# An eight-core two-layer attention and mixture kernel: q and k projected once per four heads, distances made on chip, loads in parts

## The chip, the cores and the metric

The kernel runs on the 8 cores of one Trainium2 chip, each core on its own 256 tokens, without any exchange between them. The metric is the device time in microseconds of the slowest core, over one execution. Engines of a core: TensorE (PE, with its weight loads PEld), VectorE (DVE), ScalarE (ACT), GpSimd (POOL) and SyncE (SP), which only issues DMAs here. Each runs its own list of instructions in order and waits on semaphores.

## What is computed

Two layers, each an attention and a mixture of experts, with scale, shift and gate columns that come from a conditioning vector c (one per core and layer). The change touches the first attention. Cut to what matters:

```python
qkv = (x_normed_modulated @ w_qkv).reshape(B, L, 3, H, D)        # L=256 here, H=16, D=64, x has 128 channels
q, k = rope(q), rope(k)               # x*cos + rotate_half(x)*sin; rotate_half = concat(-x2, x1), halves of 32
scores = einsum('bhid,bhjd->bhij', q, k) / sqrt(D)
kerple = -softplus(log_p) * log1p(softplus(log_a) * abs(i - j))   # per head
hdn = gelu(concat([scores, kerple], over heads) @ w1 + b1)        # for every (i, j): 32 -> 32
scores = scores + kerple + hdn @ w2 + b2                          # 32 -> 16
out = softmax(causal(scores)) @ v @ w_o
```

## The kernel before

Everything of a core stays in SBUF: activations are channels x tokens, 128 x 256, in two halves h of 128 tokens. All matrices are float32, which TensorE runs as two records per product in the profile. The heads' MLP works on units of 8 queries (L515 transposes a unit's scores so that heads and queries lie on partitions; L543 is the hidden product, L559 the logits).

The first attention before the change, in TensorE's order:

- Norm and modulation. SyncE loads `own` (x, c, head columns, identity and a matrix of 1/128, 259 KB) first (L1337), then `w_qk` in four parts of 512 KB (L1340), `mlp_w` (L1341) and `w_v` (L1342). ScalarE's queue issues `wmod` of layer 0 (384 KB, L1413), the rope tables (L1415), `dist` (756 KB: distances, shifted distances and the causal mask, L1417) and `wmod` of layer 1 (L1418). TensorE forms the means (L156), variances (L169), and the modulation columns (`setup.pe`, L1264, in three parts: one part is needed at once, parts 1 and 2 later).
- First half: for each of 8 pairs c of heads four products (L424): q and k, each once plain and once with its halves swapped in the weights, so that VectorE can multiply by cos and by signed sin (`dve_rope`, L437, two instructions of 256 columns) and GpSimd add the two (`pool_rope`, L442). Two pairs later come the pair's scores over 64 channels (`pe_score`, L455), which ScalarE copies to SBUF (L469). Between them stand the modulation products of parts 1 and 2, and `keep_warm` fillers (L132).
- Low steps: `STEPS_LOW` = 6 steps of four or two units: hidden (L543), the next transposes (L515), a projection of the second half (L424), logits of the step before (L559). The hidden product takes its input from `ta` and `tb`: score rows copied from PSUM (L525 on ScalarE, L530 on VectorE), and rows of the distance table. The latter are laid by DMA from SBUF to SBUF, `sp_windows` (L397): for each unit a window of the table `mix_tab`, shifted by 8 columns; two DMAs of 512 KB for the low units and two of 1024 KB for the high ones. They wait on the table, which ScalarE makes with Ln from `dist` (L362) and VectorE scales (L378); the add table is done later (L381, L384).
- Then the value products (L483, copied by VectorE, L488), the second half's scores, copied by ScalarE for even and by VectorE for odd pairs (L469, L475), and the softmax of the low units (L589 Exp, L601 weights, one of four units of a group by GpSimd).
- High steps: one unit each, 16 of them, with the transposes of probabilities (L625) between; at the ninth the first half's heads (L663), its output product (L677, weights `w_o`) and the norm of the next stage.

SyncE's queue, in order, behind the windows: `gate_w`, the last rows of the first experts' weights, a wait for all three modulation parts (`setup.done`, since `wmod` lies where the weights go), the first experts' weights (four DMAs of 960 KB, L1348), a wait for the four value products (`w_o` is loaded over `w_v`), `w_o` (L1351), the second attention's weights, and, after the last hidden product, the second experts' (4 x 2 MB).

PSUM has 8 banks: 0 and 1 hold projections and values, 2, 5 and 4 the steps' transposes and logits (each also half of a score pair), 6 and 7 the hidden products (6 also of a pair), 3 the norm's.

## Time and profile before

| | us |
|---|---|
| median of 3 runs | 253.91 (253.18 to 253.99) |
| the profiled execution | 253.76 |
| its span, slowest core (2) | 251.7 |
| spans of the cores | 247.2 to 251.7 |
| TensorE busy / weight loads | 235.7 (94%) / 205.3 |
| VectorE, ScalarE, GpSimd busy | 149.7, 127.8, 70.5 |

The page's slices of core 2, 6.3 us each: busy tenths of TensorE, its granted clock in tenths of full speed, and the busy share of the DMA engines:

```profile
PE   6999699788999999999999999999899999999995
...
PEclk9999769999999999999999999999999999999999
DMA  7999999800800005999700000000000000000000
```

Times in a timeline are from the start of the core's own span. "idle before <- X" is the time for which the engine did nothing, and what ended it; "issue" is time for which the profile shows no reason. A stretch's row gives its limits, its length, then busy time and instructions of PE, PEld, DVE, ACT and POOL, then the granted clock (1.00 is 2.4 GHz, 0.50 is 1.2 GHz), the share of the DMA engines and GB/s. A granted clock of 1.000 for a core means that it never fell.

### The profile page before, as it was taken

To read this page: it belongs to the slowest core of one execution; us is meant where nothing else is said; L and a number is where in the kernel's file an instruction comes from. 1 tells how busy PE (TensorE), PEld (TensorE's weight loads), DVE (VectorE), ACT (ScalarE), POOL (GpSimd) and SP (SyncE) were. 2 spreads that over 40 slices of the span, in tenths; PEclk is the share of its full clock that TensorE was granted. 3 is DMA by queue.
4 is the path that set the end of the run, shared out by engine and by line. 5 is a ranking of instruction groups with operands and counts; after the bars stand their busy time and mean duration, and the time that the engine had idled before them with its cause. 6 is when DMAs were issued, how large, how long until landed. Compare 5 with 4: busy or idle time off the path is not lost.

```text
span 251.7 us, 5542 instructions; the slowest of 8 cores (247.2 to 251.7 us)
## 1 busy us (share of the span) xinstructions
PE 235.7 (94%) x1902; PEld 205.3 (82%) x1902; DVE 149.7 (59%) x643; ACT 127.8 (51%) x396; POOL 70.5 (28%) x128
## 2 busy tenths in 40 slices
PE   6999699788999999999999999999899999999995
PEld 5978587555768657899989978878798999999994
DVE  1476066577755586955887785786455444444432
ACT  3353122684548748511223673597435565565563
POOL 3155013311000030300310231145036574356432
PEclk9999769999999999999999999999999999999999
DMA  7999999800800005999700000000000000000000
GB/s 179 305 278 181 201 199 336 281 11 8 260 1 3 0 0 185 273 295 333 256 0 3 1 0 3 1 3 3 3 0 0 3 0 4 0 0 4 3 10 12
DMA packets 7899, 22.88 MB, mean 91 GB/s; under 512 B 608, under 2 KB 5216, under 8 KB 7232
## 3 DMA queue, kind: packets, MB, share of 16 engines
q1 hardware_dynamic: 7296, 20.71, 30.0%
q10 hardware_dynamic: 576, 1.82, 2.4%
q8 instruction: 15, 0.25, 0.4%
q14 instruction: 12, 0.10, 0.1%
HBM read 19.26 MB, written 0.13 MB: 77 GB/s over the span
## 4 chain that ended last, share of the span: by engine, by line
PE 72%; DVE 8%; DMA 7%; issue 6%; ACT 5%; POOL 1%; SPq 1%; POOLq 0%; DVEq 0%
PE bank L1139 11%; PE bank L1165 10%; PE bank L757 8%; PE bank L543 7%; DMA e_w<-in_w_qk 7%; PE bank L424 4%; PE bank L559 3%; PE bank L789 3%; PE bank L125 3%; PE bank L515 2%; PE bank L663 2%; PE bank L1035 2%; PE bank L156 2%; PE bank L132 2%; PE bank L455 2%
## 5 line engine op out<-in xcount | busy, mean ns | idle before, releaser
L1149 ACT ACTIVATE scores<-bank,pars 128x128 f32<-128x128 f32 x128 | 36.5, 370 | 21.8 <-PE bank L1139 21.7
L1139 PE MATMUL bank<-scores,e_w 128*128 128x128 f32 x256 | 34.6, 278 | 0.0
L1165 PE MATMUL bank<-scores,e_w 128*128 128x128 f32 x256 | 33.9, 276 | 0.0
L1139 PEld LDWEIGHTS bank<-scores,e_w 128*128 128x128 f32 x256 | 31.1, 192 | 0.5 <-POOL scores L1119 0.2
L1165 PEld LDWEIGHTS bank<-scores,e_w 128*128 128x128 f32 x256 | 31.0, 192 | 0.0
L180 POOL TENSOR_TENSOR rstd<-var_plus_eps,neg_half 128x1 f32<-128x1 f32 x16 | 8.9, 555 | 78.5 <-DVE var_plus_eps L175 78.5
L757 PE MATMUL bank<-qk,e_w 128*128 128x128 f32 (+1 forms) x192 | 26.0, 278 | 0.0
L543 PE MATMUL bank<-e_w,mlp_w 128*128 128x256 f32 (+4 forms) x88 | 21.7, 371 | 3.3 <-issue 2.6
L1188 DVE SCALAR_TENSOR_TENSOR scores<-bank,pars,scores 128x128 f32<-128x128 f32 x32 | 11.2, 350 | 21.4 <-PE bank L1165 17.5
L757 PEld LDWEIGHTS bank<-qk,e_w 128*128 128x128 f32 (+1 forms) x192 | 22.9, 182 | 0.7 <-issue 0.3
L525 ACT ACTIVATE e_w<-bank 64x256 f32<-64x256 f32 (+4 forms) x22 | 7.4, 338 | 29.4 <-PE bank L515 29.4
L766 ACT ACTIVATE rope_parts<-bank 128x256 f32<-128x256 f32 (+1 forms) x24 | 9.1, 380 | 25.3 <-PE bank L757 20.5
L543 PEld LDWEIGHTS bank<-e_w,mlp_w 128*128 128x128 f32 x88 | 15.0, 203 | 8.3 <-issue 4.2
L442 POOL TENSOR_TENSOR qk<-rope_parts 128x256 f32<-128x256 f32 x16 | 11.8, 738 | 30.4 <-DVE rope_parts L437 30.3
L424 PE MATMUL bank<-h,e_w 128*128 128x128 f32 x128 | 19.7, 303 | 0.4 <-DVE rope_parts L437 0.3
L424 PEld LDWEIGHTS bank<-h,e_w 128*128 128x128 f32 x128 | 17.5, 211 | 1.5 <-DVE rope_parts L437 0.5
L530 DVE COPY e_w<-bank 64x256 f32<-64x256 f32 (+4 forms) x22 | 8.3, 379 | 15.0 <-PE bank L515 14.6
L961 ACT ACTIVATE logits_probs<-logits_probs 128x128 f32<-128x128 f32 (+1 forms) x32 | 14.2, 444 | 3.7 <-DVE logits_probs L951 3.7
L977 POOL TENSOR_SCALAR logits_probs<-logits_probs 128x128 f32<-128x128 f32 (+1 forms) x9 | 7.1, 798 | 27.3 <-DVE logits_probs L985 27.3
L551 ACT ACTIVATE hidden<-bank,own 128x512 f32<-128x512 f32 (+4 forms) x22 | 13.1, 596 | 2.5 <-PE bank L543 2.5
L437 DVE TENSOR_TENSOR rope_parts<-bank,rope 128x256 f32<-128x256 f32 x32 | 11.9, 418 | 4.1 <-PE bank L424 3.7
L132 PE MATMUL bank<-spare 128*128 128x128 f32 x74 | 13.4, 316 | 1.0 <-DVE spare L1477 1.0
(163 smaller groups left out, 471.6 us busy)
## 6 DMA issues: line engine op xcount, KB each, us to landing
e_w<-in_e_w SPq DMA_DIRECT2D x4, 2048.0 KB, 20.4
e_w<-in_e_w SPq DMA_DIRECT2D x4, 960.0 KB, 14.3
e_w<-in_w_qk SPq DMA_DIRECT2D x4, 512.0 KB, 11.2
e_w<-kerple_shifted SPq DMA_DIRECT2D x2, 1024.0 KB, 18.2
a_w<-in_a_w SPq DMA_DIRECT2D x1, 1041.0 KB, 8.4
e_w<-kerple_shifted SPq DMA_DIRECT2D x2, 512.0 KB, 10.5
e_w<-in_wmod ACTq DMA_DIRECT2D x2, 384.0 KB, 9.6
e_w<-in_dist ACTq DMA_DIRECT2D x1, 756.0 KB, 10.4
```

Of the source, the lines that this page charges most:

```text
L132: pe.matmul((k.spare_ps if bank is None else bank)[:, 0:P], k.spare, k.spare, start=True, stop=True)
L424: mm = pe.matmul(self.proj_ps[c % 2][:, c0:c0 + P], self.w_qk[:, 2 * c + j, a, :], self.k.h[:, tokens(h)], start=True, stop=True)
L437: op = dve.tensor_tensor(part[:, c % 2], ps, table, ALU.mult)
L442: pool.tensor_tensor(self.qk[:, 2 * c:2 * c + 2, tokens(h)], self.r1[:, c % 2], self.r2[:, c % 2], ALU.add)\
L543: mm = pe.matmul(side_by_side(self.hid_ps[n % 2][:, a * w:a * w + w], STEPS[n]), weights, step_columns(values, STEPS[n]), start=True, stop ...
L551: act.activation(self.hid[:, n % 2, 0:2 * w], self.hid_ps[n % 2][:, 0:2 * w], ACT.Gelu, bias=self.cols[:, 3:4])\
L757: mm = pe.matmul(self.up_place(h, u)[:, j, a, :], self.w[:, e, c0:c0 + n], self.xe[:, e, :], start=True, stop=True)
L961: op = act.activation(self.probs[:, at % self.SLOTS, cols], self.masked[:, at % self.MASKED, cols], ACT.Exp, scale=-1.0, bias=self.low[:, ...
L1139: mm = pe.matmul(self.h_ps[g % self.UPS][:, P * fc:P * fc + P], self.w[:, i // HALVES, e, P * fc:P * fc + P], self.xe[:, g % self.XS, :], ...
L1149: op = act.activation(self.hid[:, g % self.HS, fc, :], self.h_ps[g % self.UPS][:, P * fc:P * fc + P], ACT.Gelu, bias=self.par(i // HALVES, ...
L1165: mm = pe.matmul(self.y_ps[g % 2][:, 0:P], self.w[:, i // HALVES, e, F1 + P * fc:F1 + P * fc + P], self.hid[:, g % self.HS, fc, :], start= ...
L1188: dve.scalar_tensor_tensor(self.tw[:, e, :], self.y_ps[g % 2][:, 0:P], self.par(i // HALVES, 2 * E1 + e), self.comb[:, i % HALVES, e, :], ...
```

## The change

In the first attention q and k are taken by quads of four heads. The weights are regrouped so that one product gives the low (or high) 32 channels of four heads' q or k; four products per quad replace eight, with nothing projected twice. VectorE multiplies the four results by cos and by sin in one instruction of 1024 columns, GpSimd makes the turned halves in two instructions (a subtraction, an addition). A head's scores are now the sum of two products over 32 channels, in PSUM banks 0 to 3 or 4 to 7, one bank per head. Copies of scores take two or four heads at once. ScalarE copies the values, during the low steps, in place of VectorE after them. The distances are made on chip: a count by GpSimd, |count - row| by ScalarE, the mask by GpSimd. Loads come in smaller parts and another order, the windows in three parts, w_v behind two of them. The modulation parts 1 and 2 and the gates move into the high steps. In the low groups GpSimd weights two units of four. The routers' semaphores are merged (no instruction is added), which is left out here.

```diff
+    def pool_columns(self, pool):
+        pool.iota(self.columns, pattern=[[1, SPAN]], base=-(L - IG), channel_multiplier=0,
+                  allow_small_or_imprecise_dtypes=True).then_inc(self.k.pool_set, 1)
+    def act_distances(self, act):
+        act.wait_ge(self.k.pool_set, 2)
+        for n in range(2):
+            act.activation(self.dist[:, n, :], self.columns, ACT.Abs, bias=self.cols[:, 5 + n:6 + n])\
+               .then_inc(self.dist_ready, 1)
...
+    def sp_windows(self, sp, i):
+        first, end = self.WINDOWS[i]
+        off, width = unit_columns(end - 1)
+        keys, c0 = unit_keys(end - 1), L - IG - IG * (end - 1)
+        if i == 0:
+            sp.wait_ge(self.tabs, 1)
+        for rows, dst in ((slice(64, 128), self.ta), (slice(0, 64), self.tb)):
+            window = self.mix_tab[rows, c0:c0 + keys]
+            windows = bass.AP(tensor=window.tensor, offset=window.offset,
+                              ap=[window.ap[0], [IG, end - first], [1, keys]])
+            places = dst[rows, off:off + (end - first) * width].rearrange("p (u j) -> p u j", j=width)
+            sp.dma_start(places[:, :, 0:keys], windows).then_inc(self.mix_laid[i], 16)
...
         since(pe, self.rope_parts, at - 1)
-        for a in range(2):
-            for j in range(2):
-                c0 = P * (2 * a + j)
-                mm = pe.matmul(self.proj_ps[c % 2][:, c0:c0 + P], self.w_qk[:, 2 * c + j, a, :], self.k.h[:, tokens(h)],
-                               start=True, stop=True)
+        for n in range(4):
+            mm = pe.matmul(self.proj_ps[g % 2][:, P * n:P * n + P], self.w_qk[:, g, n, :], self.k.h[:, tokens(h)],
+                           start=True, stop=True)
         mm.then_inc(self.proj_done, 1)
...
         dve.wait_ge(self.proj_done, at + 1)
         since(dve, self.rope_done, at - 1)
-        for a, part in enumerate((self.r1, self.r2)):
-            table = self.rope[:, a, tokens(h)].unsqueeze(1).broadcast_to([P, 2, P])
-            ps = self.proj_ps[c % 2][:, 2 * P * a:2 * P * a + 2 * P].rearrange("p (j t) -> p j t", j=2)
-            op = dve.tensor_tensor(part[:, c % 2], ps, table, ALU.mult)
-        op.then_inc(self.rope_parts, 1)
...
+        tables = self.rope[:, h].unsqueeze(2).broadcast_to([P, 2, 4, P])
+        places = self.proj_ps[g % 2].rearrange("p (n t) -> p n t", n=4).unsqueeze(1).broadcast_to([P, 2, 4, P])
+        dve.tensor_tensor(self.parts[:, g % 2], places, tables, ALU.mult).then_inc(self.rope_parts, 1)
+    def pool_rope(self, pool, h, g):
+        pool.wait_ge(self.rope_parts, QUADS * h + g + 1)
+        low, high = slice(0, 4, 2), slice(1, 4, 2)
+        by_cos, by_sin = self.parts[:, g % 2, 0], self.parts[:, g % 2, 1]
+        turned = self.qk[:, 4 * g:4 * g + 4, tokens(h)]
+        pool.tensor_tensor(turned[:, low], by_cos[:, low], by_sin[:, high], ALU.subtract)
+        pool.tensor_tensor(turned[:, high], by_cos[:, high], by_sin[:, low], ALU.add).then_inc(self.rope_done, 1)
...
+    def pe_score(self, pe, h, g):
+        pe.wait_ge(self.rope_done, QUADS * h + g + 1)
+        if h == 0:
+            since(pe, self.s_act, g)
+        elif g == 0:
+            pe.wait_ge(self.logit_out, sum(len(s) for s in STEPS[:STEPS_LOW - 2]))
+            pe.wait_ge(self.v_out, 2 * HALVES)
+        elif g == 1:
+            pe.wait_ge(self.logit_out, UPB)
+        else:
+            pe.wait_ge(self.s_act, QUADS + g - 1)
+            pe.wait_ge(self.s_dve, g - 1)
         for kb in range(h + 1):
-            for hh in range(2):
-                r = slice(D0 * hh, D0 * hh + D0)
-                mm = pe.matmul(self.pair_ps[c % 2][hh][:, P * kb:P * kb + P], self.qk[r, 2 * c + 1, tokens(kb)],
-                               self.qk[r, 2 * c, tokens(h)], start=True, stop=True)
+            for half in range(2):
+                for hh in range(4):
+                    r = slice(32 * hh, 32 * hh + 32)
+                    mm = pe.matmul(self.score_banks(h, g)[:, hh, P * kb:P * kb + P], self.qk[r, 4 * g + 2 + half, tokens(kb)],
+                                   self.qk[r, 4 * g + half, tokens(h)], start=(half == 0), stop=(half == 1),
+                                   skip_group_check=True)
         mm.then_inc(self.s_done, 1)
...
     @block.sync
     def _(sp):
-        sp.dma_start(own.a, d["own"]).then_inc(k.own_loaded, 16)
-        for i in range(4):
-            part = slice(4 * i, 4 * i + 4)
-            sp.dma_start(a0.w_qk[:, part], d["w_qk"][:, part]).then_inc(a0.qk_loaded[i], 16)
+        sp.dma_start(k.x, d["x"]).then_inc(k.x_loaded, 16)
+        for g in range(QUADS):
+            sp.dma_start(a0.w_qk[:, g], d["w_qk"][:, g]).then_inc(a0.qk_loaded[g], 16)
         sp.dma_start(a0.mlp_w, d["mlp_w"]).then_inc(a0.mlp_loaded, 16)
+        a0.sp_windows(sp, 0)
+        a0.sp_windows(sp, 1)
         sp.dma_start(a0.w_v, d["w_v"]).then_inc(a0.v_loaded, 16)
-        a0.sp_windows(sp)
+        a0.sp_windows(sp, 2)
         sp.dma_start(e0.gate_w, d["gate_w"]).then_inc(e0.small_loaded, 16)
         sp.dma_start(e0.w_last, d["e0_last"]).then_inc(e0.small_loaded, 16)
...
-        act.dma_start(setup.wmod[:, 0], d["wmod"][:, 0]).then_inc(setup.w_loaded[0], 16)
+        act.dma_start(cols.a, d["cols"]).then_inc(k.cols_loaded, 16)
+        setup.load(act, 0)
         setup.act_first(act)
-        act.dma_start(a0.rope, d["rope0"]).then_inc(a0.rope_loaded, 16)
+        act.dma_start(a0.rope[:, 0], d["rope0"][:, 0]).then_inc(a0.rope_loaded0, 16)
+        act.dma_start(a0.rope[:, 1], d["rope0"][:, 1]).then_inc(a0.rope_loaded1, 16)
         setup.act(act)
-        act.dma_start(a0.dist, d["dist"]).then_inc(a0.dist_loaded, 16)
-        act.dma_start(setup.wmod[:, 1], d["wmod"][:, 1]).then_inc(setup.w_loaded[1], 16)
+        a0.act_distances(act)
...
         for n in range(STEPS_LOW):
             if n + 1 < STEPS_LOW:
                 a0.act_ta(act, n + 1)
             a0.act_gelu(act, n)
-        for g in range(GROUPS // 2):
+            if n >= 2:
...
     @block.tensor
     def _(pe):
-        pe.wait_ge(spare_set, 1)
+        pe.wait_ge(dve_set, 1)
         keep_warm(pe, k, 4)
-        pe.wait_ge(k.own_loaded, 16)
+        pe.wait_ge(k.x_loaded, 16)
+        pe.wait_ge(dve_set, 2)
         norms[0].pe_mean(pe, AT_A0, x(0))
         norms[1].pe_mean(pe, AT_A0, x(1))
         keep_warm(pe, k, 1)
         norms[0].pe_var(pe, AT_A0)
+        norms[1].pe_var(pe, AT_A0)
         setup.pe(pe, 0)
+        pe.wait_ge(k.cols_loaded, 16)
         norms[0].pe_wide(pe, AT_A0)
+        norms[1].pe_wide(pe, AT_A0)
         keep_warm(pe, k, 3)
-        for c in range(PAIRS):
-            a0.pe_project(pe, 0, c)
-            if c == 0:
-                norms[1].pe_var(pe, AT_A0)
-            if c == 2:
-                norms[1].pe_wide(pe, AT_A0)
-            if c == 3:
+        for g in range(QUADS):
+            a0.pe_project(pe, 0, g)
+            if g == 2:
                 pe.wait_ge(norms[1].normed, 1)
-            if c > 1:
-                a0.pe_score(pe, 0, c - 2)
-        a0.pe_project(pe, 1, 0)
-        a0.pe_score(pe, 0, PAIRS - 2)
-        setup.pe(pe, 1)
-        a0.pe_project(pe, 1, 1)
-        a0.pe_score(pe, 0, PAIRS - 1)
-        keep_warm(pe, k, 3, a0.hid_ps[1])
+                pe.wait_ge(setup.copied, 1)
+            if g >= 2:
+                a0.pe_score(pe, 0, g - 2)
+        for g in range(2):
+            a0.pe_project(pe, 1, g)
+            a0.pe_score(pe, 0, QUADS - 2 + g)
+        keep_warm(pe, k, 6, b[3])
         a0.pe_transpose(pe, 0)
-        setup.pe(pe, 2)
         for n in range(STEPS_LOW):
             a0.pe_hidden(pe, n)
             if n + 1 < STEPS_LOW:
                 a0.pe_transpose(pe, n + 1)
-            if n + 2 < PAIRS:
+            if n < 2:
                 a0.pe_project(pe, 1, n + 2)
+            else:
+                a0.pe_values(pe, n - 2)
             if n >= 1:
                 a0.pe_logits(pe, n - 1)
-        a0.pe_values(pe, 0)
         a0.pe_score(pe, 1, 0)
         a0.pe_logits(pe, STEPS_LOW - 1)
-        a0.pe_values(pe, 1)
-        for c in range(1, PAIRS):
-            a0.pe_score(pe, 1, c)
-        a0.pe_values(pe, 2)
+        for g in range(1, QUADS):
+            a0.pe_score(pe, 1, g)
         a0.pe_transpose(pe, STEPS_LOW)
-        a0.pe_values(pe, 3)
         for n in range(STEPS_LOW, len(STEPS)):
             at = n - STEPS_LOW
...
                 a0.pe_transpose(pe, n + 1)
             if at == 1:
                 a0.pe_turn(pe, 0)
+                setup.pe(pe, 1)
+            if at == 3:
+                setup.pe(pe, 2)
```

## Rows read from the trace of the kernel before

**Rows 1.** Cores: span from first to last instruction and mean granted clock.

```profile
core 0: 250.2 us, clock 1.000
...
core 2: 251.7 us, clock 0.984
...
core 7: 251.2 us, clock 0.993
```

**Rows 2.** Timeline, TensorE, core 7: start, length (us), operation, count, [idle before, releaser].

```profile
7.59 1.23 PE L156 MATMUL bank<-own 128*128 128x128 f32 x4 [4.48 <-DMA own<-in_own]
...
12.35 1.91 PE L424 MATMUL bank<-h,e_w 128*128 128x128 f32 x8
...
23.27 1.16 PE L424 MATMUL bank<-h,e_w 128*128 128x128 f32 x8
...
26.29 0.83 PE L1264 MATMUL bank<-silu_c,e_w 128*128 128x1 f32 x6
...
29.34 0.43 PE L515 MATMUL bank<-own,scores 32*128 32x32 f32 x4
...
29.70 1.50 PE L1264 MATMUL bank<-silu_c,e_w 128*128 128x1 f32 x12
...
31.06 0.83 PE L543 MATMUL bank<-e_w,mlp_w 128*128 128x128 f32 x4
...
49.06 1.10 PE L483 MATMUL bank<-w_v_o,h 128*128 128x512 f32 x2 [1.38 <-DVE rope_parts L437]
...
60.46 0.78 PE L543 MATMUL bank<-e_w,mlp_w 128*128 128x160 f32 x4
...
78.34 2.02 PE L677 MATMUL bank<-qk,w_v_o 128*128 128x128 f32 x16
```

**Rows 3.** Timeline, TensorE, core 2.

```profile
9.29 1.91 PE L424 MATMUL bank<-h,e_w 128*128 128x128 f32 x8
...
30.83 1.19 PE L543 MATMUL bank<-e_w,mlp_w 128*128 128x128 f32 x4 [2.10 <-issue]
...
52.82 1.16 PE L455 MATMUL bank<-qk 64*128 64x128 f32 x16
...
57.80 0.71 PE L455 MATMUL bank<-qk 64*128 64x128 f32 x8 [0.28 <-DVE scores L475]
...
78.94 2.02 PE L677 MATMUL bank<-qk,w_v_o 128*128 128x128 f32 x16
```

**Rows 4.** Core 2, one stretch: length; busy by engine; granted clock; DMA share; GB/s.

```profile
28.70:30.80 2.10, 0.03 (x1) 0.00 (x1) 0.00 (x0) 0.00 (x0) 0.00 (x0) 0.53 1.07 194
```

**Rows 5.** Groups by line and shape, core 2: busy us, mean ns of one | idle before.

```profile
L437 DVE TENSOR_TENSOR rope_parts<-bank,rope 128x256 f32<-128x256 f32 x32 | 11.9, 418 | 4.1 <-PE bank L424 3.7
...
L442 POOL TENSOR_TENSOR qk<-rope_parts 128x256 f32<-128x256 f32 x16 | 11.8, 738 | 30.4 <-DVE rope_parts L437 30.3
...
L737 DVE TENSOR_TENSOR qk<-h,bank 128x512 f32<-128x512 f32 x4 | 2.8, 688 | 0.4 <-PE bank L125 0.2
```

**Rows 6.** Timeline, ScalarE and VectorE, core 2, around the distance tables.

```profile
14.98 0.72 ACT L362 ACTIVATE kerple_bias_mask<-e_w,softplus 128x504 f32<-128x504 f32 x1 [6.34 <-DMA e_w<-in_dist]
...
16.33 0.48 DVE L378 TENSOR_SCALAR kerple_shifted<-kerple_shifted,softplus 128x504 f32<-128x504 f32 x1 [1.11 <-ACT kerple_shifted L362]
```

**Rows 7.** Timeline, SyncE's DMA queue, core 7.

```profile
19.56 6.91 SPq L397 DMA_DIRECT2D e_w<-kerple_shifted  x4
...
60.52 0.33 SPq L1351 DMA_DIRECT2D w_v_o<-in_w_o  x1
```

**Rows 8.** DMA issues, core 2: count, KB each, median us to landing.

```profile
e_w<-in_e_w SPq DMA_DIRECT2D x4, 960.0 KB, 14.3
...
w_v_o<-in_w_o SPq DMA_DIRECT2D x1, 512.0 KB, 5.1
```

**Rows 9.** Stretches of core 2, columns as in group 4.

```profile
42.00:44.00 2.00, 2.00 (x15) 1.45 (x14) 1.25 (x9) 0.46 (x1) 0.73 (x1) 1.00 1.02 375
...
100.00:105.00 5.00, 4.49 (x40) 4.07 (x39) 4.90 (x14) 3.52 (x12) 2.08 (x2) 1.00 0.98 269
```

More of the change, by code:

```diff
@@ L28 @@
 NQ = 2 * PAIRS
+QUADS = H0 // 4
 IG = 8
@@ L313, in __init__ @@
         weights = Place(k.e1_flat)
-        self.w_qk = weights.take([P, NQ, 2, P])
+        self.w_qk = weights.take([P, QUADS, 4, P])
+        self.parts = weights.take([P, 2, 2, 4, P])
         self.ta, self.tb = weights.take([P, UCOLS]), weights.take([P, UCOLS])
@@ L457, in pe_score, with score_parts @@
         mm.then_inc(self.s_done, 1)
-    def score_parts(self, h, c):
+    def score_parts(self, h, g, first, count):
         runs = slice(P * h // RUN, (P * h + P * (h + 1)) // RUN)
-        for hh in range(2):
-            yield self.scores[:, runs, 2 * c + hh, :], self.pair_ps[c % 2][hh][:, 0:P * (h + 1)].rearrange("p (g i) -> p g i", i=RUN)
-    def act_scores(self, act, h, c):
-        act.wait_ge(self.s_done, PAIRS * h + c + 1)
-        for dst, src in self.score_parts(h, c):
-            op = act.activation(dst, src, ACT.Copy, scale=D0 ** -0.5)
-        op.then_inc((self.s_even, self.s_odd)[c % 2], 1)
@@ L472, in dve_scores @@
-    def dve_scores(self, dve, h, c):
-        dve.wait_ge(self.s_done, PAIRS * h + c + 1)
-        for dst, src in self.score_parts(h, c):
-            op = dve.tensor_scalar(dst, src, D0 ** -0.5, None, ALU.mult)
-        op.then_inc((self.s_even, self.s_odd)[c % 2], 1)
+        dst = self.scores[:, runs, 4 * g + first:4 * g + first + count, :].rearrange("p g h i -> p h g i")
+        src = self.score_banks(h, g)[:, first:first + count, 0:P * (h + 1)].rearrange("p h (g i) -> p h g i", i=RUN)
+        return dst, src
@@ L1251, in act, with load @@
     def act(self, act):
-        act.wait_ge(self.k.own_loaded, 16)
+        act.wait_ge(self.k.cols_loaded, 16)
         act.activation(self.silu, self.c, ACT.Silu).then_inc(self.silu_ready, 1)
     PARTS = ((0, 0, 1), (0, 1, 2), (1, 0, 2))
+    def load(self, eng, part):
+        l, first, last = self.PARTS[part]
+        cols = slice(3 * first, 3 * last)
+        eng.dma_start(self.wmod[:, l, cols], self.k.d["wmod"][:, l, cols]).then_inc(self.w_loaded[part], 16)
     def pe(self, pe, part):
@@ L1260, in pe @@
         pe.wait_ge(self.silu_ready, 1)
-        pe.wait_ge(self.w_loaded[l], 16)
+        pe.wait_ge(self.w_loaded[part], 16)
         since(pe, self.copied, part)
@@ L1297, in build @@
     sb = k.sb
-    k.bank = [k.ctx.enter_context(nc.psum_tensor(f"bank{i}", [P, BANK], F32))[:] for i in range(BANKS)]
-    own = Place(sb("own", [P, L + 2 + 4 + 2 * P]))
-    k.x, k.c, k.head_cols = own.take([P, L]), own.take([P, 2]), own.take([P, 4])
-    k.ident, k.mean_mat = own.take([P, P]), own.take([P, P])
+    k.banks = k.ctx.enter_context(nc.psum_tensor("bank", [P, BANKS * BANK], F32))[:]
+    k.bank = [k.banks[:, BANK * i:BANK * i + BANK] for i in range(BANKS)]
+    cols = Place(sb("cols", [P, 2 + 7 + P]))
+    k.c, k.head_cols, k.ident = cols.take([P, 2]), cols.take([P, 7]), cols.take([P, P])
+    k.x, k.mean_mat = sb("x", [P, L]), sb("mean_mat", [P, P])
     k.h = sb("h", [P, L])
@@ L1366, in _ @@
         pool.memset(k.neg_half, -0.5)
-        pool.memset(k.euler, float(np.e)).then_inc(ready, 1)
-        pool.wait_ge(ready, 1)
+        pool.memset(k.euler, float(np.e)).then_inc(k.pool_set, 1)
+        a0.pool_columns(pool)
+        pool.wait_ge(k.pool_set, 1)
         a0.pool_zero(pool)
+        a0.pool_softplus(pool)
         norms[0].pool_root(pool, AT_A0)
+        norms[1].pool_root(pool, AT_A0)
+        a0.pool_future(pool)
         for h in range(HALVES):
-            for c in range(PAIRS):
-                a0.pool_rope(pool, h, c)
-                if h == 0 and c == 0:
-                    norms[1].pool_root(pool, AT_A0)
+            for g in range(QUADS):
+                a0.pool_rope(pool, h, g)
         for h in range(HALVES):
@@ L1485, in _ @@
         norms[1].dve_center(dve, AT_A0, x(1), hx(1))
+        dve.wait_ge(k.cols_loaded, 16)
+        a0.dve_magnitude(dve)
         norms[0].dve_eps(dve, AT_A0)
         norms[1].dve_square(dve, AT_A0, hx(1))
+        norms[1].dve_eps(dve, AT_A0)
         setup.dve_scales(dve, 0)
@@ L2004, in head_columns @@
     log_p, log_a, b2 = (np.tile(np.repeat(v, RUN), IG // RUN) for v in (log_p, log_a, b2))
-    return np.stack([log_p, log_a, b2, np.tile(b1, P // b1.size)], 1)
+    row = (RUN * (np.arange(P) // (RUN * H0)) + np.arange(P) % RUN).astype(np.float32)
+    return np.stack([log_p, log_a, b2, np.tile(b1, P // b1.size), row, -row, -((row + IG // 2) % IG)], 1)
 def own(i, core):
@@ L2012, in own @@
     c = np.stack([np.asarray(i["L0_c"])[core], np.asarray(i["L1_c"])[core]], 1)
-    ident, mean = np.eye(P, dtype=np.float32), np.full((P, P), 1.0 / P, np.float32)
-    return {"own": np.ascontiguousarray(np.concatenate([x, c, head_columns(i), ident, mean], 1))}
+    return {"x": np.ascontiguousarray(x), "cols": np.ascontiguousarray(np.concatenate([c, head_columns(i), np.eye(P, dtype=np.float32)], 1))}
 def kernel(**inputs):
```

241 lines of the change are left out of this document (119 added, 122 removed).

## The prediction

> **What bounds the kernel now.** I read the cores first. The profiled execution took 253.76 us, of which core 2's span is 251.7 us; 2.06 us lie outside every span. Core 7 ends only 0.5 us before core 2, and core 0 another 1.0 us before that [rows 1]. Then I followed TensorE on two cores, because TensorE is busy for 94% of the span and its list is in order, so each stage can be measured between two of its instructions. Call P the first projection (L424), T the first transposes of the scores (L515), H0 the first hidden product (L543), H6 the first hidden product of the high steps, W the output product (L677). On core 7 these stand at 12.35, 29.34, 31.06, 60.46 and 78.34 [rows 2]. From W to the end core 7 takes 172.86 us and core 2 (W at 78.94) 172.76 us [rows 1, 3]. Nothing after W is edited apart from two routers' semaphores, which add no instruction, so the sum is: when does W start on the last core, plus 172.8.
>
> What the reader is to see: core 7 starts late, because its block `own` lands late, but from P on TensorE has almost no idle time until H0 [rows 2]. Core 2 has P at 9.29, 3 us earlier, and loses that lead: its H0 starts after 2.10 us in which it waits for nothing the profile shows, that is for a DMA, the table windows [rows 3]. TensorE is granted 0.53 there, so mostly the lower of its two levels, 1.2 GHz [rows 4]. So two things bound the first 30 us: TensorE's own list (all cores) and the windows (the cores that start early).
>
> **The start.** `own` (259 KB) is split: x alone is 128 KB, at the head of SyncE's queue; identity and columns come by ScalarE's queue, and less is in flight beside them. Core 7 waits 4.48 us for `own` before its mean product at 7.59 [rows 2]. The gain lies between nothing and 3.1 us (core 2's lead at P [rows 3]). I take 1.15, since half of the bytes in front go but the first landing remains. The variance product of the second half now stands ahead of the modulation product; I price it at 0.4 inside that. P at 11.2 instead of 12.35.
>
> **P to T.** Before: 17.0 us. Ten groups of four projections at about 1.1 (the eight-record row at 23.27), eight pairs of scores at 0.42, 0.8 of modulation (26.29), 0.9 of filler [rows 2], and small products of the norms. After: six groups of projections, 6.5; four groups of scores; filler doubled, 1.8; modulation gone. A score group is now 8 products over 32 rows each, 16 records, where two pairs had 8 records over 64 rows. No row has 32-row pieces that use four row groups at once. Nearest: 16 records over 64 rows take 1.16 and 8 take 0.71 [rows 3], 0.056 each beside 0.25 of filling; 128-row records take 0.13 each [rows 2]. Halving the rows more than halved the record, so the lower end is 0.028, the upper 0.13 if the pieces don't overlap. I take 0.04, nearer to the 64-row row, as each record still has to be issued. A first-half group is 0.9, a second-half one (32 records) 1.5. TensorE's sum is 6.5 + 3.6 + 1.8 = 11.9.
>
> Page "TensorE: Matmul & The Clock Gate" of the Trainium skill, section "LDWEIGHTS (loading the stationary operand)", says that a load's time goes by its columns and that 32 rows cost as much as 128. The 64-row rows above show overlap between loads of different row groups; whether four overlap, no row shows, so it is a rival below.
>
> Do the other engines keep up? VectorE's product over 1024 elements: 0.418 for 256 and 0.688 for 512 give 0.27 more per 256, so 1.23 per group. GpSimd has two additions of 256, 2 x 0.738 = 1.48 [rows 5]. TensorE needs 1.1 + 0.9 = 2.0 per group, so both stay behind it. T at 11.2 + 11.8 = 23.0.
>
> **T to H0 and the tables.** ScalarE waited 6.34 us for the distances and began its tables at 14.98; the shifted table was scaled at 16.33 + 0.48, 7.5 us after core 2's P [rows 3, 6]. SyncE then issued the windows, on core 7 at 19.56 [rows 7]. Now a count on GpSimd and two Abs of some 0.7 each (the size of L362's table) replace the load and run during the norms. The table waits for the softplus, right after P on VectorE, then 1.4 for two tables, the first rotation, and 0.48: windows issued about 2.8 after P, at 14.0. They are a quarter of the low bytes, with the rest of the low ones behind and w_v behind those. H0 comes 0.75 after T (transposes 0.36, copies, one step of latency), at 23.75, 9.8 us after the issue. I therefore cost the windows at nothing; if this cover fails, see the third rival. The 12-record modulation product that stood between T and H0 (29.70) [rows 2] has left, which is where 1.72 becomes 0.75. The add table (two passes, each at least the 0.48 of the row of L378) ends on VectorE behind the last rotation, about when T ends, so it costs nothing or 0.3.
>
> **H0 to H6.** 29.4 us before on core 7, of which about 1.1 is lower clock (core 0, granted 1.000, needs less [rows 1]). Low steps: of six projection groups two remain, and four value products (half of the 1.10 row's pair stands for 0.55 a record, 1.05 a product [rows 2]) take the other places; the sum hardly changes, but the 1.38 wait for the last rotation [rows 2] goes. Quad 0 of the second half starts at H0 + 15.9. From there: four groups at 1.5, 6.0; between quad 0 and quad 1, whose banks hold the step tiles, an eviction of 512 (0.69 [rows 5]) and the last logits, 1.2; behind quad 3 two evictions of 0.69 and the weights ahead of them, 1.8; transposes and copies, 1.1. Together 10.1; values and score pairs took 11.4 (49.06 to 60.46). H6 at 23.75 + 26.0 = 49.75. The gates and scales move behind this; VectorE has room in the high steps. ScalarE takes the value evictions beside its Gelus.
>
> **H6 to W: two things are given back.** Before 17.9. First, the modulation products move into the second and fourth high step, where TensorE has no gap: 1.4 in full and 0.6 of the other, whose rest lies under the wait for the Gelu table: +2.0, W ready at 69.65. Second, and larger: SyncE waits for the third modulation product before it issues the first experts' weights, and w_o stands behind them in the same queue. That product used to end at 31.06 [rows 2], now it ends in the fourth high step: three steps of 2.0 us, 0.9 within the step, 0.6 + 1.4: H6 + 8.9 = 58.6. Behind it come 4 x 960 + 512 KB, 4.46 MB. At 375 GB/s (42 to 44 us) this is 11.9 us, at 269 (100 to 105) 16.6 [rows 9]. Latency beside the bytes: w_o alone took 5.1 [rows 8], of which 1.4 is transfer, so up to 3.7. I take 15.0, nearer to the first rate, which the same transfers had. w_o lands at 73.6; W waits 4.0 us (from 2 to 9). Before, w_o was issued at 60.52 and W came 17.8 us later [rows 2, 7]: it had cover, and the change takes it.
>
> After such an idle stretch the clock fell in rows 4; I charge 1.3 for half-speed steps, less 0.4 for exponentials that end under the wait: +0.9.
>
> **Sum.** 73.6 + 172.8 + 0.9 = 247.3 span, + 2.06 = 249.4 us. Against the profiled 253.76 that is -4.4: start -1.15, P to T -5.2, T to H0 -1.0, H0 to H6 -3.4, products +2.0, wait +4.0, clock +0.9, and -0.5 because core 7 and not core 2 is last. The median of the runs is 0.15 above the profiled execution, which I leave out.
>
> **Rivals.** (1) The output product doesn't wait: w_o lands within 11 us of the last modulation product. For it: queues are empty by then. Against it: 11.9 us at the best rate. 249.4 - 4.0 - 0.9 = 244.5 us; chance 0.14. (2) Slower: the 32-row products don't overlap. There are 64 + 128 = 192 score records; at 0.13 each instead of 0.04 this adds 17 us, 266 us; it decides the sign from 0.068 a record on, where 192 x 0.028 eats 5.3 us. For it: twice as many weight loads as before; against it: the overlap of 64-row pieces. Chance 0.07. By the rule of the skill's page named above, each load would take its full time again, and the result would lie between the two. (3) The windows are still last: they take 14 us from the scaled table to H0 as on core 2 (16.81 to 30.83 [rows 3, 6]), so H0 at 28 and not 23.75, +4.3: 253.7 us, no difference. For it: half-size runs of 64 keys, 256 B. Against it: a quarter of the bytes, and nothing queued ahead. Page "DMA: Bandwidth & Descriptors" of the Trainium skill, section "Specifications", wants at least 512 B for line rate, which speaks for it; no row shows 256 B. Chance 0.06. (4) The wait for w_o is 6 to 9 us, or the clock falls also in the gaps between score groups, with TensorE at some 60% there: 252.5 us; chance 0.15. The forecast has 0.58, with 246.5 to 251.5 of its own.
>
> **Range and chances.** From rival 1 to most of rival 4: 244.0 to 253.2. A measurement tells about 0.3% apart. Faster than 253.15: 0.84; within 0.3%: 0.09 (rival 3, the end of 4); slower: 0.07.
>
> **What would show it.** P to T near 11.8 on every core; no idle before H0 that a DMA ends; score records near 0.04; TensorE idle for about 4 us before L677's successor with the DMA of w_o as releaser, DMA quiet from about 35 to 58 us and busy after; the part behind W unchanged. It is wrong if w_o comes in time, if GpSimd's additions pace the groups, or if low clock appears between the second half's score groups.

## The result: slower, 260.96 us where 249.4 was forecast

| | before | after |
|---|---|---|
| median, us | 253.95 (253.18 to 255.11) | 260.96 (259.94 to 261.45) |
| ratio, 95% interval | | 1.0273 (1.024 to 1.0306) |
| profiled execution, its longest span | 253.76, 251.7 (core 2) | 261.37, 258.7 (core 5) |
| TensorE, VectorE, ScalarE, GpSimd busy | 235.7, 149.7, 127.8, 70.5 | 236.7, 144.4, 127.7, 75.8 |

The runs of before beside each experiment had medians from 253.0 to 253.95. The sign was wrong, and the time lies outside the range. The page's slices of core 5 after the change (6.5 us each; the row of TensorE's busy share, its granted clock, the DMA engines):

```profile
PE   6998997499991999999999999999899999999995
...
PEclk9999999755698699999999999999999999999999
DMA  6769920000799000999900000000000000000000
```

Before, core 2's clock had one dip, in the two slices from 25 to 38 us. Now that is gone, and there are two others, a long one from 45 us and a short one from 82 us, with a slice between them in which TensorE is 0.1 busy. The shortest and the longest span, and the highest and the lowest clock, of the eight cores:

```profile
core 3: 251.4 us, clock 0.951
core 4: 254.4 us, clock 0.966
core 5: 258.7 us, clock 0.947
...
core 7: 253.1 us, clock 0.946
```

In [rows 1] they had 0.984 to 1.000. TensorE's timeline on core 5, columns as in [rows 2]; L451 is the projection (P), L496 the scores, L561 the transposes (T), L589 the hidden product, L1318 the modulation product, L726 the output product (W):

```profile
9.91 4.91 PE L451 MATMUL bank<-h,e_w 128*128 128x128 f32 x24
...
22.40 0.43 PE L561 MATMUL bank<-cols,scores 32*128 32x32 f32 x4
23.52 0.68 PE L589 MATMUL bank<-e_w,mlp_w 128*128 128x128 f32 x4 [0.69 <-DVE e_w L576]
...
44.32 1.17 PE L496 MATMUL bank<-qk 32*128 32x128 f32 x32 [0.48 <-ACT scores L514]
47.57 0.47 PE L561 MATMUL bank<-cols,scores 128*128 128x128 f32 x2 [2.08 <-issue]
48.80 1.41 PE L589 MATMUL bank<-e_w,mlp_w 128*128 128x160 f32 x4 [0.76 <-ACT e_w L571]
...
60.94 2.72 PE L1318 MATMUL bank<-silu_c,e_w 128*128 128x1 f32 x12
...
83.01 3.78 PE L726 MATMUL bank<-qk,w_v_o 128*128 128x128 f32 x16 [5.88 <-DMA w_v_o<-in_w_o]
```

Down to H6, at 48.80, nothing came later than forecast: P, T, H0 at 9.91, 22.40, 23.52. H6 itself takes 1.41 us for the product that took 0.78 before [rows 2]. From there on two things go wrong. First, the granted clock is at its lower level, 1.2 GHz, for some 20 us on this core, as on cores 3 and 7; on the others it is back after 10 to 14 us. Stretches of core 5, columns as in [rows 4]:

```profile
45.00:48.50 3.50, 0.96 (x21) 0.57 (x14) 3.37 (x10) 3.50 (x21) 1.77 (x4) 0.96 0.02 5
48.50:60.00 11.50, 10.73 (x43) 8.49 (x44) 4.61 (x24) 3.73 (x9) 1.52 (x3) 0.50 0.00 0
60.00:68.00 8.00, 8.00 (x35) 6.06 (x35) 2.05 (x7) 1.48 (x4) 0.00 (x0) 0.50 0.23 75
68.00:75.00 7.00, 6.90 (x42) 5.01 (x44) 4.16 (x23) 2.51 (x8) 0.00 (x0) 0.95 1.00 268
...
82.00:90.00 8.00, 6.55 (x28) 5.66 (x28) 1.26 (x4) 0.34 (x1) 0.00 (x0) 0.57 0.29 118
```

In the 3.5 us ahead of it TensorE did 0.96 us of work. Second, SyncE's queue (columns as in [rows 7]) could not start on the experts' weights (L1405) before the third modulation product had ended at 63.66, and w_o (L1408) stood behind them:

```profile
25.22 2.04 SPq L1402 DMA_DIRECT2D e_w_last<-in_e_last  x1
63.69 3.31 SPq L1405 DMA_DIRECT2D e_w<-in_e_w  x4
67.05 0.50 SPq L1408 DMA_DIRECT2D w_v_o<-in_w_o  x1
```

w_o landed 15.9 us after its issue, 19.3 after the modulation product. The waits for it were 3.7 to 8.4 us on the eight cores, and W came at 78.3 to 83.0.

### The profile page after: what moved, and what is told of

It reads as the page before. It is cut to its first block, busy times and chain, and to the rows that moved or that the text cites. A ratio compares the mean times of both kernels' runs of the same rounds, so it can differ in the third digit from the quotient of the medians.

```text
span 258.7 us, 5570 instructions; the slowest of 8 cores (251.4 to 258.7 us)
## 1 busy us (share of the span) xinstructions
PE 236.7 (91%) x1940; PEld 206.1 (80%) x1940; DVE 144.4 (56%) x610; ACT 127.7 (49%) x382; POOL 75.8 (29%) x135
## 3 DMA queue, kind: packets, MB, share of 16 engines
q10 hardware_dynamic: 864, 1.12, 1.5%
## 4 chain that ended last, share of the span: by engine, by line
PE 70%; DMA 7%; DVE 7%; ACT 7%; issue 4%; POOL 2%; SPq 1%; POOLq 0%; DVEq 0%
PE bank L1188 10%; PE bank L1214 10%; PE bank L806 7%; PE bank L589 6%; DMA w_v_o<-in_w_o 6%; PE bank L838 3%; PE bank L126 3%; ACT logits_probs L635 3%; PE bank L451 3%; PE bank L157 3%; PE bank L605 2%; PE bank L133 2%; PE bank L726 2%; PE bank L1084 2%; PE bank L1318 2%
## 5 line engine op out<-in xcount | busy, mean ns | idle before, releaser
L589 PE MATMUL bank<-e_w,mlp_w 128*128 128x256 f32 (+4 forms) x88 | 24.4, 408 | 2.6 <-ACT e_w L571 1.2
L1237 DVE SCALAR_TENSOR_TENSOR scores<-bank,pars,scores 128x128 f32<-128x128 f32 x32 | 11.2, 350 | 21.4 <-PE bank L1214 17.6
L589 PEld LDWEIGHTS bank<-e_w,mlp_w 128*128 128x128 f32 x88 | 17.2, 229 | 7.0 <-ACT e_w L571 3.4
L815 ACT ACTIVATE rope_parts<-bank 128x256 f32<-128x256 f32 (+1 forms) x24 | 9.1, 380 | 25.3 <-PE bank L806 20.5
L647 POOL TENSOR_SCALAR logits_probs<-logits_probs,inv_row_sum 128x32 f32<-128x32 f32 (+5 forms) x10 | 6.2, 627 | 30.2 <-DVE inv_row_sum L656 30.2
L133 PE MATMUL bank<-spare 128*128 128x128 f32 x80 | 14.0, 313 | 1.0 <-DVE spare L1542 1.0
L605 PE MATMUL bank<-hidden,mlp_w 128*64 128x256 f32 (+4 forms) x88 | 13.9, 398 | 0.5 <-ACT hidden L597 0.5
L597 ACT ACTIVATE hidden<-bank,cols 128x512 f32<-128x512 f32 (+4 forms) x22 | 13.1, 596 | 2.0 <-PE bank L589 1.9
L133 PEld LDWEIGHTS bank<-spare 128*128 128x128 f32 x80 | 12.0, 221 | 1.7 <-DVE spare L1542 1.0
L635 ACT ACTIVATE logits_probs<-logits_probs,neg_row_max 128x32 f32<-128x32 f32 (+7 forms) x32 | 12.8, 402 | 0.0
## 6 DMA issues: line engine op xcount, KB each, us to landing
w_v_o<-in_w_o SPq DMA_DIRECT2D x1, 512.0 KB, 15.9
```

What stands on the lines that cost most here:

```text
L133: pe.matmul((k.spare_ps if bank is None else bank)[:, 0:P], k.spare, k.spare, start=True, stop=True)
L589: mm = pe.matmul(side_by_side(self.hid_ps[n % 2][:, a * w:a * w + w], STEPS[n]), weights, step_columns(values, STEPS[n]), start=True, stop ...
L597: act.activation(self.hid[:, n % 2, 0:2 * w], self.hid_ps[n % 2][:, 0:2 * w], ACT.Gelu, bias=self.cols[:, 3:4])\
L605: mm = pe.matmul(self.step_ps(n)[64 * half:64 * half + 64, 0:w], self.w2, self.hid[:, n % 2, half * w:half * w + w], start=False, stop=Tru ...
L635: op = act.activation(self.probs[:, cols], self.probs[:, cols], ACT.Exp, bias=self.neg[:, u:u + 1], accum_out=self.tot[:, u:u + 1])
L815: act.activation(self.tanh[0:self.rows(u), at % 2], self.up_place(h, u)[:, :, 0, :], ACT.Tanh, scale=0.5)\
```

## The experiments

Theory A, formed from these rows: two causes that add up. The gap ahead of the transposes of step 6 (2.08 us) lowers the clock for the first high steps; and w_o is late because the modulation product on which SyncE waits has moved into the high steps. Rivals put the loss on the 32-row products, the quad scores or the DMA traffic as such.

**1. w_o's load ahead of the experts' weights.**

```diff
+        sp.wait_ge(a0.v_done, 2 * HALVES)
+        sp.dma_start(a0.w_o, d["w_o0"]).then_inc(a0.o_loaded, 16)
         sp.wait_ge(setup.done, len(setup.PARTS))
...
```

> The changed kernel with the load of w_o (and its wait for the four value products) moved ahead of SyncE's wait for the modulation products, so that it no longer stands behind the first experts' weights. Theory A (queue): the output product L726 waited 3.6 to 8.4 us for w_o because the load was issued behind 3.84 MB that wait for the late modulation product. Then no wait is left there, TensorE passes from the heads to the output product without a gap, the clock doesn't fall after it, and the slowest core gains 6 to 8 us: 253 to 255 us. The half-speed stretch of the high steps stays (granted 0.5 for some 13 to 20 us). Rival B (bandwidth): the load is slow because the memory is; then a wait of 2 us or more stays and the time is 257 us or above.

Measured: 252.69 us, ratio to before 0.9925 (0.9884 to 0.9966). This one move gives back 8.3 us. w_o is now issued at 38 to 39 us and lands in 3.3 to 4.1, and W has no wait on any core. The low clock in the high steps stays. TensorE's timeline on core 5:

```profile
49.08 1.41 PE L589 MATMUL bank<-e_w,mlp_w 128*128 128x160 f32 x4 [0.78 <-ACT e_w L571]
...
61.22 2.72 PE L1318 MATMUL bank<-silu_c,e_w 128*128 128x1 f32 x12
```

SyncE's queue on the same core:

```profile
38.76 0.34 SPq L1404 DMA_DIRECT2D w_v_o<-in_w_o  x1
63.97 3.14 SPq L1407 DMA_DIRECT2D e_w<-in_e_w  x4
```

**2. Work in the gap, w_o's load where the change put it.** The products write a bank that nobody reads then.

```diff
+        pe.wait_ge(a0.s_dve, 3)
+        keep_warm(pe, k, 7, b[0])
         a0.pe_transpose(pe, STEPS_LOW)
+        keep_warm(pe, k, 2, b[0])
```

> The changed kernel with filler products in TensorE's two gaps before the first high step: seven between the last score group and the transposes, once bank 0 is free, and two behind the transposes. Theory A: the gap of 2.1 us there makes the granted clock fall, and this costs about 6 us up to the third modulation product; with the filler the clock stays at 1.00 through the high steps, that product ends 8.9 us after the first high hidden product and not 14.9, and w_o lands as much earlier; but its wait stays at 4 to 8 us, because it is counted from that product: 253 to 256 us. Rival C (the clock is all): with full speed the wait for w_o also vanishes, and the time is below 250 us. Rival D: the low clock has another cause than this gap (the 32-row products, the sum of all cores' work); then it falls all the same and the time is 261 us.

Measured: 254.35 us, 1.0034 (1.0007 to 1.0061). Core 6:

```profile
44.94 1.83 PE L133 MATMUL bank<-spare 128*128 128x128 f32 x14
47.08 0.48 PE L561 MATMUL bank<-cols,scores 128*128 128x128 f32 x2 [0.32 <-issue]
47.49 0.71 PE L133 MATMUL bank<-spare 128*128 128x128 f32 x4
48.34 0.78 PE L589 MATMUL bank<-e_w,mlp_w 128*128 128x160 f32 x4
...
55.35 1.50 PE L1318 MATMUL bank<-silu_c,e_w 128*128 128x1 f32 x12
...
77.52 3.78 PE L726 MATMUL bank<-qk,w_v_o 128*128 128x128 f32 x16 [9.16 <-DMA w_v_o<-in_w_o]
```

The transposes don't come later for the added products. The clock stays up, and the third modulation product ends H6 + 8.5. But the wait for w_o stays, 6.6 to 9.2 us on the eight cores where it was 3.7 to 8.4, and behind it the output product takes 3.78 us for 2.02. Experiment 3 differs from this one only in w_o's place; so the 9.2 us between them are that wait and the clock behind it.

**3. Both.**

> Both edits together. Theory A: the two losses add, W (the output product) starts 19.9 us after the first high hidden product at 48.8, so at 68.7, and 172.8 us later the core ends: 241.5 us of span, 243.6 us in all, or up to 246 us where a core starts later or its clock falls for one stretch. Rival: something else is late next (the first experts' weights, which are now issued at about 58 us and land at 74 us), and the time is 248 us or more.

Measured: 245.19 us, 0.9641 (0.9602 to 0.9679), faster than either kernel. Three of its four executions took 244.59 to 245.41. In the fourth, the profiled one, which took 251.29, seven cores have spans of 241.5 to 242.7 with W at 68.6 to 69.7; core 4's clock fell all the same behind the first hidden product, and its W came at 76.37. That is the price of the low clock on one core, 7 us.

**4. The kernel before, with modulation parts 2 and 3 late.** The opposite test of the queue: no other part of the change is in it.

```diff
-        setup.pe(pe, 1)
...
-        setup.pe(pe, 2)
...
                 a0.pe_turn(pe, 0)
+                setup.pe(pe, 1)
+            if at == 3:
+                setup.pe(pe, 2)
...
```

Their scales and gates move to the same steps on VectorE.

> The kernel before with one part of the change alone: the second and third modulation products and their scales and gates move into the second, third, fourth and fifth high steps, nothing else. Theory A: the high steps begin at 60.5 us as before, the third product ends near 69.5 us, the first experts' weights and w_o behind them land 15 to 19 us later, at 84.5 to 88.5 us, where the output product stood at 78.9: +5.5 to +9.5 us, and 1 to 2 us for the clock after the wait: 260 to 265 us. Rival B: only the products' own 2 us show: 256 us.

Measured: 263.45 us, 1.0372 (1.0337 to 1.0406). This one part costs the old kernel 9.5 us, all of it behind H6: with the products gone from the first half, H6 came at 56.3 to 58.7 us on the eight cores, before at 56.5 to 61.1. Core 0:

```profile
57.57 0.78 PE L543 MATMUL bank<-e_w,mlp_w 128*128 128x160 f32 x4
...
64.57 1.50 PE L1264 MATMUL bank<-silu_c,e_w 128*128 128x1 f32 x12
...
86.03 3.78 PE L677 MATMUL bank<-qk,w_v_o 128*128 128x128 f32 x16 [8.44 <-DMA w_v_o<-in_w_o]
```

H6 is at full clock here, as in [rows 2]: the old order has no such gap ahead of it.

**5 and 6. The two fillers apart, w_o first.** Seven products ahead of the transposes alone, then two behind them alone.

> The kernel with w_o loaded first and only the seven products in the gap ahead of the high steps' first transposes; the two behind those transposes are left out. Theory A (the clock falls because of the 2.1 us in which TensorE does nothing before the transposes of step 6; what follows that is short enough): the granted clock stays full through the high steps, the run is within 1 us of the 245.2 with nine products. Rival (the second gap, the 0.7 us between the transposes and the first hidden product of step 6, counts as much): the clock falls there, the third modulation product ends some 15 us behind H6, and the time is that of w_o first alone, 252.7.

> The other half: w_o first, and only the two products behind the transposes of step 6. Theory A: the clock has fallen before they run, so the low clock stays through the first high steps and the time is 252.7 to 253.2. Rival (the second gap counts): the clock is full or comes back soon, the time is near 246.

Measured: seven, 251.08 us (248.97 to 251.3), 0.9881 (0.9841 to 0.9922); two, 252.19 us, 0.9942 (0.9908 to 0.9977). The time with seven lies nearer to the rival's 252.7 than to theory A's 246. Its cores show why:

```profile
core 0: 249.0 us, clock 0.964
core 1: 240.8 us, clock 1.000
...
core 5: 246.6 us, clock 0.979
...
core 7: 242.7 us, clock 0.998
```

With seven, six cores keep the clock, and two fall in the second hidden product (1.34 and 1.41 us for 0.78). With two, none of the cores keeps it (0.959 to 0.979). In the five executions with seven, one to five of the eight cores fell. So most of the effect comes with the gap of 2.08 us, and leaving the 0.76 us behind the transposes open tips single cores; the metric takes the slowest of eight, so the time gains little, and the interval with seven still overlaps that of experiment 1. Whether it is the place of the products or only their number, seven against two, these two runs don't separate.

**7. Modulation products 2 and 3 back in the first half**, and their scales on VectorE with them; the rest of the change as it is.

```diff
-        keep_warm(pe, k, 6, b[3])
+        setup.pe(pe, 1)
+        keep_warm(pe, k, 3, b[2])
         a0.pe_transpose(pe, 0)
         for n in range(STEPS_LOW):
             a0.pe_hidden(pe, n)
+            if n == 2:
+                setup.pe(pe, 2)
...
```

> The changed kernel with modulation products 2 and 3 and their scales taken back into the first half (product 2 in the place of three of the six idle-time products before the first transposes, product 3 in the 0.58 us gap of low step 2); w_o's load stays behind the first expert weights, and no products fill the gap before the high steps. Theory A: SP passes its wait for the modulation near 30 us instead of 64, the expert weights and w_o are in long before the output product, W has no wait; the low clock in the first high steps stays; the high steps lose the modulation products (2.2 us at full clock, 4.0 at the low one): 250 (249 to 251.5). Rival B (4 MB of expert weights in flight at 30 to 50 us slow the windows, and so low steps and scores): H6 comes 2 us or more later and the time is no better than w_o first alone, 252.7 or above. Rival D (the wait for w_o isn't caused by where the modulation stands): still over 3 us of wait, time near 258.

Measured: 248.82 us, 0.979 (0.973 to 0.985): 12.1 us less than the changed kernel. On core 5 SyncE issues the experts' weights at 29.9 us instead of 63.7 and w_o at 38.8; W has no wait on any core. H6 came at 48.1 to 49.1 on five cores and at 51.6 to 52.2 on three. That looks like rival B, but the time is theory A's or better, and those three cores were granted 0.67 to 0.70 at 25 to 30 us (a fourth, core 0, 0.70 at 20 to 25 us): the clock had fallen in the low steps, where ahead of the first transposes modulation product 2, one column wide, now stands in the place of three filling products.

**8. The same with the nine products of experiment 2.** In this kernel, against the wording of its expectation, w_o's load stays behind the experts' weights.

> The same with w_o's load moved ahead of the expert weights and the nine products around the transposes of step 6. Theory A: w_o first with all fillers gave 245.2; the modulation products leave the high steps (2.2 us at full clock) and cost at most 0.4 in the first half: 243.2 (242.5 to 244). Rival B (early expert weights cost what they save): 245 or above, with H6 later than 48.5.

Measured: 245.09 us, 0.9655 (0.9632 to 0.9678). W has no wait on any core: w_o in its old place is no loss once the modulation is early. Five cores have spans of 239.8 to 240.3, three of 241.6 to 242.1; four were again granted less than 1.000. One of them, core 6, around the first transposes:

```profile
21.84 0.92 PE L133 MATMUL bank<-spare 128*128 128x128 f32 x6
22.69 0.43 PE L562 MATMUL bank<-cols,scores 32*128 32x32 f32 x4
23.81 0.89 PE L590 MATMUL bank<-e_w,mlp_w 128*128 128x128 f32 x4 [0.70 <-DVE e_w L577]
24.64 0.69 PE L562 MATMUL bank<-cols,scores 64*128 64x64 f32 x4
25.25 2.07 PE L451 MATMUL bank<-h,e_w 128*128 128x128 f32 x8
```

Eight projection records take 2.07 us where they took 1.16: a third place where the clock falls, around T and the gap of 0.70 us ahead of H0, with three of the change's six filling products ahead of it.

**9. All of it, in the gaps.** All six products ahead of T stay; modulation product 2 goes behind T, into the 0.69 us; product 3 into low step 2; nine products around the transposes of step 6; w_o first.

```diff
         keep_warm(pe, k, 6, b[3])
         a0.pe_transpose(pe, 0)
+        setup.pe(pe, 1)
...
```

> All at once: modulation product 2 in the gap behind the first transposes (0.69 us idle in the profiles), product 3 in the gap of low step 2, all six products ahead of the first transposes kept, nine around the transposes of step 6, and w_o's load ahead of the expert weights. Theory A (the low clock at 24 to 27 us that three of eight cores showed with only three products ahead of the first transposes came from that gap): the clock is full on every core from 15 to 80 us, H6 within 0.5 us of 48.8, W at 67 on all cores, time 242.5 (242 to 243.5), against 245.1 with three. Rival (that low clock came with the modulation products, whose right-hand sides are one column wide): some cores fall at 24 us again, the time is 245.

Measured: 243.3 us (242.64 to 243.6), 0.961 (0.9592 to 0.9628), the best version. Seven cores are granted 1.000 and one 0.991, and W comes at 64.4 to 67.8. Core 4:

```profile
21.44 1.60 PE L133 MATMUL bank<-spare 128*128 128x128 f32 x12
22.98 0.43 PE L562 MATMUL bank<-cols,scores 32*128 32x32 f32 x4
23.34 0.83 PE L1319 MATMUL bank<-silu_c,e_w 128*128 128x1 f32 x6
24.10 0.68 PE L590 MATMUL bank<-e_w,mlp_w 128*128 128x128 f32 x4
...
67.84 2.02 PE L727 MATMUL bank<-qk,w_v_o 128*128 128x128 f32 x16
```

Between T and H0 nothing is idle any more: 1.12 us, as without the modulation product in between. So a product one column wide in that place does not by itself bring the low clock. This run puts the three filling products back and fills the gap at once, so it doesn't tell which of the two kept the clock.

**10. The first half's projections twice**, on the kernel of experiment 3; the second set writes the same numbers over the first.

```diff
-        for n in range(4):
+        for n in (0, 1, 2, 3) * (2 - h):
```

> The 245.2 us kernel (w_o first, nine products around the transposes of step 6) with each projection of the first half computed twice, 8 products for 4 (the second writes the same numbers). Theory A (the first half up to the first transposes is bound by TensorE, projections 1.16 and scores 0.73 us a group beside 1.23 on VectorE and 1.5 on GpSimd): each group costs 0.58 us more, the first transposes come 2.3 us later and the time is 247.5. Rival (the rope bounds the stage): the first transposes come less than 1 us later, the time is under 246.2.

Measured: 246.81 us, 0.9738 (0.9715 to 0.976); by the two ratios that is 2.5 us above experiment 3, by the medians 1.6. P to T is 14.4 to 15.8 us on the eight cores instead of 12.1 to 12.5, 2.3 us later or more, as theory A said; the time lies between theory A's 247.5 and the rival's 246.2. TensorE's list sets the length of this stage, and in the change it is shorter: P to T took 17.0 to 18.2 us before.

## Why the prediction was wrong

**The step that failed: the clock of the first high steps.** The sum took them at full clock without saying so: "three steps of 2.0 us, 0.9 within the step, 0.6 + 1.4: H6 + 8.9". It priced the gap behind quad 3 by its length (1.8 us, measured 2.08) and gave it no effect on what follows; "clock +0.9" was charged behind the wait for w_o alone. Rival 4 (chance 0.15) had "the wait for w_o is 6 to 9 us, or the clock falls also in the gaps between score groups" at 252.5. The wait came near it (3.7 to 8.4 us, 5.88 on core 5), the fall did not come there: between the score groups the clock was 1.00 on every core. It came behind the last group, and it reached far into the high steps. Working from core 5, the missing term and the mis-sized ones add up:

| | forecast | measured | difference |
|---|---|---|---|
| H6 | 49.75 | 48.80 | -0.95 |
| third modulation product ends | H6 + 8.9 | H6 + 14.86 | +5.96 |
| from there to W, behind w_o's landing | 15.0 | 19.35 | +4.35 |
| W to the end, with the clock behind the wait | 172.8 + 0.9 | 175.7 | +2.0 |
| outside the span | 2.06 | 2.67 | +0.6 |
| time | 249.4 | 261.37 | +12.0 |

**The clock ahead of H6 (+6.0).** Experiments 2, 3, 5 and 6 show it: with the gap filled the product ends at H6 + 8.5, in place of the forecast's 8.9. In the change as it was, it ended at H6 + 14.86 on the three cores with the 20 us of low clock and at H6 + 12.8 to 13.7 on the five others. The row that should have warned was in the argument already, but it was misread. The prediction says that the clock fell "after such an idle stretch" in [rows 4]. That row has 0.53 over the stall of 2.10 us itself: the clock was down 0.3 us after the stall's start (at 29.0 us), so the idle time had hardly begun. And in the same execution it fell on cores 3, 5, 6 and 7 as well, at 30.4 to 32.1 us, where TensorE had no idle time. Core 7 before, columns as in [rows 4]:

```profile
30.00:32.00 2.00, 2.00 (x17) 1.78 (x17) 0.10 (x1) 0.07 (x1) 0.00 (x0) 0.87 1.05 210
32.00:34.00 2.00, 2.00 (x11) 1.88 (x11) 1.39 (x6) 0.74 (x2) 0.16 (x1) 0.50 1.08 203
```

What TensorE had done just before on all five cores, as on the three that kept the clock, is T and the 12-record modulation product, one column wide [rows 2]. Experiment 4 has that product elsewhere, and there one core of eight fell around T, behind a gap of 1.29 us. So the old kernel already stood at the edge around T, and the page's busy share did not show it. What of it lowers the clock stays open.

**The wait for w_o (mechanism right, size off).** That w_o is late since its cover is gone was forecast with its chain of causes, and experiments 1, 4 and 7 confirm each link. From the product's end to W it took 19.35 us, where I took 15.0 from bounds of 11.9 and 20.3 (16.6 + 3.7); 3.4 of them passed before w_o's own issue, while SyncE issued the four loads ahead of it. The better of two rates was chosen because "the same transfers had" it; in fact the DMA ran at 268 GB/s at 68 to 75 us. At full clock the wait would have been 6.6 to 9.2 us (experiment 2), not 4.0. So even without the clock the forecast was 5 us short: 254.35, that is no gain at all. The two errors hide each other in part, since a slow TensorE waits less for w_o (3.7 to 8.4 us against 6.6 to 9.2).

**The clock behind the wait (mis-sized).** Charged 0.9, measured 2.0: the output product alone took 3.78 instead of 2.02 (+1.76).

**What held.** P at 7.7 to 10.6 us on the eight cores (forecast 11.2 on the last): the start gave 1.8 us where 1.15 was taken, but in experiment 1, whose start is the same, the last P stood at 11.1. P to T 12.49 (11.8). T to H0 1.12 (0.75), with the windows issued at 13.58 and no DMA that ends an idle time there, so rival 3 fell. H0 to H6 25.3 (26.0). VectorE's 1024-element product took 1.224 us (forecast 1.23), GpSimd's two additions 1.55 (1.48). Score records of 32 rows took 0.03 to 0.05 us each (forecast 0.04; bounds 0.028 and 0.13), so rival 2 fell. Groups of after by line and shape, core 5, columns as in [rows 5]:

```profile
L464 DVE TENSOR_TENSOR e_w<-bank,rope 128x1024 f32<-128x1024 f32 x8 | 9.8, 1224 | 4.6 <-PE bank L451 4.5
...
L473 POOL TENSOR_TENSOR qk<-e_w 128x256 f32<-128x256 f32 x8 | 6.2, 781 | 0.0
L472 POOL TENSOR_TENSOR qk<-e_w 128x256 f32<-128x256 f32 x8 | 6.1, 767 | 8.4 <-DVE e_w L464 8.4
```

The Trainium skill's page "TensorE: Matmul & The Clock Gate", section "🔬 Part 3: Packing small matmuls — row/col tiling", says that a weight load overlaps with a running product only where their row groups differ; with four row groups in turn the trace agrees: 64 records from 41.77 to 43.84 us, 0.032 each.

**The changed kernel's own worth.** The gain up to H6 was real: forecast 10.7 us on core 7 (60.46 to 49.75), measured 13.6 (46.82), and 48.80 on core 5, the last at the end. Rival 1's number for a kernel without the wait, 244.5, is close to what experiment 3 measured (245.19), which had nine filling products more: it rested, as the forecast did, on a full clock in the high steps.

## What to carry to other kernels

When work is moved behind a stage, follow each semaphore that it raises to the queue that waits on it, and take the lower of two observed rates for what stands there unless something excludes it. List every gap on TensorE that the new order leaves, also the short ones, and give each the low clock's price for what follows until rows show otherwise; read the granted clock in short stretches, since it also fell where TensorE was busy; 2.5 us of products that compute nothing were worth 7.5 us here (experiments 1 and 3). Look at all cores: a gap at the edge takes some cores and not others, and the slowest one is the time.

## What the runs showed of the hardware

- On all eight cores the granted clock fell around a gap of 2.08 us, and it stayed at the lower level for 10 to 20 us, though TensorE was busy nearly all the while (on core 5 8.00 of 8.00 us at 0.50 from 60 to 68 us). Before, a gap of 1.38 us ahead of the value products [rows 2] left it at 1.00 on every core. On core 2 before, around the stall of [rows 4], it was low from 28.8 us and back at 1.00 from 36 us on. The Trainium skill's page "TensorE: Matmul & The Clock Gate", section "A second HAM failure mode: psum-queue depth-cycling", tells of a clock that goes back and forth because TensorE is idle briefly and often between groups of products. This case's trace agrees in that short gaps were enough (0.48, 2.08 and 0.76 us from the last score group to H6); it shows one long fall and no going back and forth.
- The granted clock fell on five cores before while TensorE was busy without a break on four of them, at the transposes and a modulation product one column wide, and it was low for 3 to 7 us.
- The same program keeps the clock on some cores and loses it on others within one execution: six to two in experiment 5, four to four in the low steps of experiments 7 and 8, seven to one in experiment 3's profile. Which cores fall was not found out.
- Whether the low clock could be avoided by shortening the gap itself (the exponentials and evictions that the transposes of step 6 stand behind), instead of filling it, was not tried.
